# The second routed mixture: ranked and scattered block by block, its late chains placed tile by tile

## The edit

- The first three ranking parts become one block each (`ROUTED_PARTS`: four parts in place of three). The gate of block 0 moves into the attention of block 2, that of block 1 to the beginning of block 3; their scatters (8 indirect DMAs each) are issued after units (2, 2) and (3, 1) in place of 16 in a row in the last block. TensorE waits for three parts and the first table before the mixture.
- The last block's output, norm, gate, ranks and the next layer's projections are placed by tile `n`, not by step `k`.
- Each group's tiles are finished at the group's end (`ends_group`): the last hidden transposes, down projections and stores of group 0 come before the first tile of group 1.
- The sum of block 0 and the projections of layer 4 move some tiles earlier; the norm and transpose of block 1 move into the first scores of layer 4.
- In layer 4, GpSimd issues the gather of block 2 after the first `shift` and that of block 3 after the `shift` of unit (0, 3).

ScalarE's copies move with the rest and are cut from the diff, as are some waits and choices of PSUM bank.

```diff
@@ -167,17 +167,21 @@
...
-ROUTE_LOGITS_AT, ROUTE_GATES_AT = {(0, 1): 0, (0, 2): 1, (2, 9): 2}, {(0, 4): (0, 0), (1, 8): (0, 1), (1, 10): (0, 2),
-                                                                    (2, 10): (1, 0), (3, 2): (1, 1), (3, 4): (1, 2)}
-ROUTE_EXP_AT, ROUTE_RANK_AT, ROUTE_SLOTS_AT, ROUTE_TABLE_AT = {(0, 5): 0, (3, 0): 1}, {(2, 2): 0, (3, 7): 1}, {(2, 3): 0, (3, 8): 1}, {(2, 5): 0}
-LAST_AO_STEP, LAST_Y_STEP, LAST_SUM_STEP, LAST_NORM_STEP, LAST_XT_STEP, LAST_LOGITS_STEP, LAST_GATES_STEP, LAST_RANK_STEP = 0, 1, 1, 2, 3, 4, 4, 7
-SUM_STEP, NORM_STEP, XT_STEP = {19: 0, 21: 1}, {20: 0, 22: 1}, {21: 0, 23: 1}
-PE_PREP_STEP, DVE_PREP_STEP, ACT_PREP_STEP = 22, 22, {22: ["q", "k"], 23: ["q1", "k1"]}
+ROUTE_LOGITS_AT = {(2, 1, 6): 0, (3, 0, 1): 1, (3, 2, 9): 2}
+ROUTE_GATES_AT = {(2, 1, 7): (0, 0), (2, 1, 10): (0, 1), (2, 2, 2): (0, 2), (3, 0, 2): (1, 0), (3, 0, 5): (1, 1), (3, 0, 8): (1, 2),
+                  (3, 2, 10): (2, 0), (3, 3, 2): (2, 1), (3, 3, 4): (2, 2)}
+ROUTE_EXP_AT = {(2, 1, 8): 0, (3, 0, 3): 1, (3, 3, 0): 2}
+ROUTE_RANK_AT, ROUTE_SLOTS_AT, ROUTE_TABLE_AT = {(2, 2, 5): 0, (3, 1, 6): 1, (3, 3, 7): 2}, {(2, 2, 6): 0, (3, 1, 7): 1, (3, 3, 8): 2}, (3, 1, 9)
+LAST_AO_TILE, LAST_Y_TILE, LAST_SUM_TILE, LAST_STATS_TILE, LAST_NORM_TILE, LAST_XT_TILE, LAST_LOGITS_TILE = 0, 1, 1, 2, 4, 6, 7
+LAST_GATES_TILES, LAST_EXP_TILE, LAST_RANK_TILE, LAST_SLOTS_TILE, LAST_TABLE_TILE = {8: 0, 9: 1, 11: 2}, 8, 12, 13, 15
+SUM_TILE, STATS_TILE, NORM_TILE, XT_TILE = {34: 0, 44: 1}, {35: 0, 45: 1}, {37: 0}, {38: 0}
+PE_PREP_TILE, DVE_PREP_TILE, ACT_PREP_TILE = {40: 0, 41: 1, 42: 2}, {43: 2}, {40: ["q"], 41: ["k"], 42: ["q1"], 44: ["k1"]}
+SECOND_NORM_ITEM, SECOND_XT_ITEM = 2, 6
 START_ROUTED_SUM, START_ROUTED_STATS, START_ROUTED_NORM, START_ROUTED_XT, START_ROUTED_OUT = (
-    {(1, 2): 2, (2, 5): 3}, {(1, 3): 2, (2, 6): 3}, {(1, 8): 2, (3, 1): 3}, {(2, 2): 2, (3, 4): 3}, {(2, 3): 2, (3, 5): 3})
+    {(1, 2): 2, (3, 1): 3}, {(1, 3): 2, (3, 2): 3}, {(1, 9): 2, (3, 7): 3}, {(2, 2): 2, (3, 9): 3}, {(2, 3): 2, (3, 10): 3})
 BEFORE = {L1_MOE: 0, L2_MOE: 2}
@@ -194,7 +198,12 @@
...
-ROUTED_PARTS = [(0, 0, GROUP_TILES), (1, 0, NT), (1, NT, GROUP_TILES)]
+ROUTED_PARTS = [(b // GROUP_BLOCKS, b % GROUP_BLOCKS * NT, (b % GROUP_BLOCKS + 1) * NT) for b in range(NB)]
+def ends_group(k):
+    return k % PAIRS == PAIRS - 1
...
@@ -774,10 +783,9 @@
...
                 n0 = norm_index(p, b)
+                rstd(n0, LN_EPS)
                 if p == L2_GQA:
-                    wait(var_ready, n0 + 1)
                     g.tensor_copy(blk(X1, b), YB[:, :, :].rearrange("p a b -> p (a b)")).then_inc(x_saved, 1)
-                rstd(n0, LN_EPS)
@@ -886,23 +894,14 @@
...
                         post_save(p - 1, NB - 1)
-                    if L == 3 and is_first(b):
-                        if gg == 0:
-                            gather(p - 1, 2)
-                        if gg == 1:
-                            post_root(p - 1, 2)
-                            gather(p - 1, 3)
-                        if gg == 2:
-                            post_save(p - 1, 2)
-                            post_root(p - 1, 3)
-                        if gg == 3:
-                            post_save(p - 1, 3)
+                    if L == 3 and is_first(b) and gg in (1, 3):
+                        post_root(p - 1, 2 + gg // 2)
+                    if L == 3 and is_first(b) and gg == 2:
+                        post_save(p - 1, 2)
                     if gg == 1 and end:
...
                         post_save(LAYERS[end[0]]["phase"], end[1])
-                    if gg == 2 and L == 2 and is_last(b):
-                        scatter(L2_MOE, 0)
                     if gg == 2 and ahead:
@@ -910,6 +909,12 @@
...
                         shift(*ahead)
+                    if L == 2 and (b, gg) in ((2, 2), (3, 1)):
+                        scatter(L2_MOE, b - 2)
+                    if L == 3 and is_first(b) and gg == 1:
+                        gather(p - 1, 3)
+                    if L == 3 and is_first(b) and gg == 3:
+                        post_save(p - 1, 3)
                 sequence(L, unit)
@@ -957,17 +962,20 @@
...
                 post_root(LAYERS[BEFORE[p]]["phase"], NB - 1)
-                scatter(p, 1)
                 scatter(p, 2)
+                scatter(p, 3)
                 gather(p, 0)
...
                 gather(p, 1, range(NT, 2 * NT))
+                prep_pool(AFTER[p], 0)
                 post_save(p, 0)
+                for gg in range(3):
+                    place_v(AFTER[p], 0, gg)
                 post_root(p, 1)
-                start_pool(AFTER[p])
                 post_save(p, 1)
                 shift(AFTER[p], 0, 0)
+                gather(p, 2)
...
@@ -1534,14 +1549,14 @@
...
                                 post_norm(p - 1, START_ROUTED_NORM[g, i])
-                        if L == 2 and is_last(b):
-                            if (g, i) in ROUTE_GATES_AT:
-                                part, step = ROUTE_GATES_AT[g, i]
+                        if L == 2:
+                            if (b, g, i) in ROUTE_GATES_AT:
+                                part, step = ROUTE_GATES_AT[b, g, i]
                                 gates(L2_MOE, part, [step])
-                            if (g, i) in ROUTE_SLOTS_AT:
-                                slots(L2_MOE, ROUTE_SLOTS_AT[g, i])
-                            if (g, i) in ROUTE_TABLE_AT:
-                                table(L2_MOE, ROUTE_TABLE_AT[g, i])
+                            if (b, g, i) in ROUTE_SLOTS_AT:
+                                slots(L2_MOE, ROUTE_SLOTS_AT[b, g, i])
+                            if (b, g, i) == ROUTE_TABLE_AT:
+                                table(L2_MOE, 0)
                         if prep:
@@ -1724,24 +1739,26 @@
...
                         v.tensor_tensor(HH[k % 2 * 2 + j], bank[n % 2][:, HID2:2 * HID2], AS[n % 2], ALU.mult).then_inc(hh_ready, 1)
-                    if k == LAST_SUM_STEP:
-                        post_sum(before, NB - 1)
-                        post_stats(before, NB - 1)
-                    if k == LAST_NORM_STEP:
-                        post_norm(before, NB - 1)
-                    if LAST_GATES_STEP <= k < LAST_GATES_STEP + 3:
-                        gates(p, 2, [k - LAST_GATES_STEP])
-                    if k == LAST_RANK_STEP:
-                        slots(p, 2)
-                        dve.drain()
-                        table(p, 1)
-                    if k == DVE_PREP_STEP:
-                        prep_dve(AFTER[p], 0, 2)
-                    if k in SUM_STEP:
-                        post_sum(p, SUM_STEP[k])
-                        post_stats(p, SUM_STEP[k])
-                    if k in NORM_STEP:
-                        post_norm(p, NORM_STEP[k])
+                        if n == LAST_SUM_TILE:
+                            post_sum(before, NB - 1)
+                        if n == LAST_STATS_TILE:
+                            post_stats(before, NB - 1)
+                        if n == LAST_NORM_TILE:
+                            post_norm(before, NB - 1)
+                        if n in LAST_GATES_TILES:
+                            gates(p, 3, [LAST_GATES_TILES[n]])
+                        if n == LAST_SLOTS_TILE:
+                            slots(p, 3)
+                        if n == LAST_TABLE_TILE:
+                            table(p, 1)
+                        if n in SUM_TILE:
+                            post_sum(p, SUM_TILE[n])
+                        if n in STATS_TILE:
+                            post_stats(p, STATS_TILE[n])
+                        if n in NORM_TILE:
+                            post_norm(p, NORM_TILE[n])
+                        if n in DVE_PREP_TILE:
+                            prep_dve(AFTER[p], 0, DVE_PREP_TILE[n])
...
@@ -2053,6 +2070,8 @@
...
                             score(L, 0, 0, i)
+                            if i == SECOND_XT_ITEM:
+                                xt(p - 1, 1, bank[6])
                         pe.wait_ge(ys_ready, GROUPS * QUADS)
@@ -2105,18 +2124,25 @@
...
                         if end and (g, i) == end_at(L, b)["xt"]:
+                            if L == 2 and b > 1:
+                                pe.wait_ge(slots_ready, b - 1)
                             xt(LAYERS[end[0]]["phase"], end[1], bank[6])
...
                             mm(bank[5][:, 0:2], ones[:, :], qa[:, 0, 0:2], start=True, stop=True).then_inc(qm_ready, 1)
-                        if L == 2 and is_last(b):
-                            if (g, i) in ROUTE_LOGITS_AT:
-                                logits(L2_MOE, ROUTE_LOGITS_AT[g, i], bank[6] if g == 0 else bank[1])
-                            if (g, i) in ROUTE_RANK_AT:
-                                if ROUTE_RANK_AT[g, i] == 0:
+                        if L == 2:
+                            if (b, g, i) in ROUTE_LOGITS_AT:
+                                part = ROUTE_LOGITS_AT[b, g, i]
```

(109 more changed lines are left out.)

## The program it belongs to

```python
x = x + einsum('bso,ho->bsh', attn, wo)              # grouped-query attention, HD = 8
h = _rmsnorm(x, ln2_w).reshape(-1, 128)              # T = 2048 tokens
rprobs = softmax(einsum('th,eh->te', h, gate_w))     # E = 8 experts
topw, topi = top_k(rprobs, 2)
topw = topw / sum(topw)
wfull = zeros((T, 8)).at[arange(T)[:, None], topi].set(topw)
for e in range(8):
    g = silu(h @ w13[e, :256].T) * (h @ w13[e, 256:].T)
    out = out + einsum('tf,hf->th', g, w2[e]) * wfull[:, e:e + 1]
x = layernorm(x_in + (x + out))                      # then the attention of layer 4
```

## Baseline

| | before |
|---|---|
| median of 3 runs | 1338.32 us (1337.95 to 1339.88) |
| the profiled execution's own time | 1339.65 us |
| its span in the trace | 1337.7 us, 23806 instructions |
| PE / DVE / ACT / POOL busy | 85% / 66% / 52% / 25% |
| mean granted TensorE clock | 0.932 |

### Profiler output for the unedited kernel

How to read it: one execution, slowest core, us unless ns; L and a number is a source line. 1 busy time by engine, 2 the same in 40 slices (tenths; PEclk the granted TensorE clock), 3 DMA queues, 4 the chain that set the end, 5 groups by cost and what they waited for, 6 DMA issues and landing times.

```text
span 1337.7 us, 23806 instructions
## 1 busy us (share of the span) xinstructions
PE 1131.4 (85%) x7746; PEld 585.4 (44%) x7746; DVE 878.3 (66%) x2426; ACT 699.1 (52%) x1291; POOL 337.4 (25%) x634
## 2 busy tenths in 40 slices
PE   3346899999899999899999999995879568999886
PEld 1222223223355566545445555552556223455445
DVE  5876778787556556767677787775333457668746
ACT  2221676767653444366556666664535244666543
POOL 3332212210020020213313332315225244232112
PEclk7575999999999999999999999998889688999999
DMA  9613322311000020133332412210223221221001
GB/s 286 248 77 107 108 55 99 109 44 37 2 0 1 1 101 25 30 120 104 102 97 69 174 36 80 70 34 34 76 64 95 91 84 29 80 80 47 2 1 32
DMA packets 83811, 98.02 MB, mean 73 GB/s; under 512 B 7435, under 2 KB 71796, under 8 KB 83450
## 3 DMA queue, kind: packets, MB, share of 16 engines
q1 hardware_dynamic: 75562, 89.30, 21.0%
q0 software_dynamic: 2048, 4.20, 1.0%
q10 hardware_dynamic: 6080, 3.02, 0.8%
HBM read 50.38 MB, written 45.22 MB: 71 GB/s over the span
## 4 chain that ended last, share of the span: by engine, by line
PE 53%; issue 16%; DVE 10%; POOL 7%; DMA 4%; ACT 4%; DVEq 2%; POOLq 1%; SPq 1%; ACTq 0%
PE bank L1997 11%; PE bank L2012 11%; PE bank L1981 9%; PE bank L1962 3%; PE bank L2280 3%; PE bank L2281 3%; PE bank L2293 2%; POOL SHARED L954 2%; PE bank L1999 2%; DMA KS<-scr_k 2%; DVE masked_scores L1477 2%; POOL slots_x L942 2%; DVE M L1480 1%; PE bank L1894 1%; DVE N L1308 1%
## 5 line engine op out<-in xcount | busy, mean ns | idle before, releaser
L1135 ACT ACTIVATE PT<-bank 128x512 f32<-128x512 f32 (+1 forms) x784 | 425.6, 568 | 285.1 <-PE bank L1999 215.7
L1981 PE MATMUL bank<-KS,QS 125*128 125x512 bf16 (+3 forms) x1024 | 310.0, 332 | 32.0 <-DMA KS<-scr_k 11.2
L1997 PE MATMUL bank<-QS,KS 128*128 128x512 bf16 (+3 forms) x1024 | 306.1, 326 | 19.4 <-ACT PT L1135 7.8
L1480 DVE TENSOR_REDUCE M<-bank 128x1 f32<-128x512 f32 (+2 forms) x400 | 257.8, 686 | 87.1 <-PE bank L1981 50.4
L1477 DVE CUSTOM_DVE_ANT_0 masked_scores<-bank,maskw 128x384 bf16<-128x384 f32 (+1 forms) x384 | 229.7, 622 | 108.6 <-PE bank L1981 101.2
L2012 PE MATMUL bank<-PT,VA 128*32 128x512 f32 (+3 forms) x2048 | 214.2, 490 | 1.3 <-ACT PT L1135 1.0
L1997 PEld LDWEIGHTS bank<-QS,KS 128*128 128x128 bf16 x1024 | 99.7, 99 | 228.5 <-ACT PT L1135 153.0
L1999 PE MATMUL bank<-identb,maskw 128*128 128x128 bf16 x768 | 149.3, 221 | 0.0
L1981 PEld LDWEIGHTS bank<-KS,QS 125*128 125x128 bf16 x1024 | 100.7, 99 | 106.4 <-DVE M L1480 27.0
L857 POOL CAST MS<-M 128x16 bf16<-128x16 f32 x64 | 12.6, 197 | 335.4 <-DVE M L1480 335.4
L1999 PEld LDWEIGHTS bank<-identb,maskw 128*128 128x128 bf16 x768 | 75.9, 99 | 21.8 <-issue 8.1
(11 more groups left out here) (285 smaller groups left out, 1681.6 us busy)
## 6 DMA issues: line engine op xcount, KB each, us to landing
scr_q<-PQ SPq DMA_DIRECT2D x48, 384.0 KB
QS<-scr_q SPq DMA_DIRECT2D x64, 288.0 KB
scr_k<-PK SPq DMA_DIRECT2D x24, 384.0 KB
KS<-scr_k SPq DMA_DIRECT2D x32, 288.0 KB
slots_x<-S SPq DMA_DIRECT2D x2, 4096.0 KB, 30.1
QS<-MSB SPq DMA_DIRECT2D x192, 4.0 KB
MW<-in_m_w SPq DMA_DIRECT2D x1, 3072.0 KB, 13.4
S<-slots_x SPq DMA_DIRECT2D x46, 64.0 KB, 1.9
```

What stands on the lines that cost most here:

```text
L1135: a.activation(PT[kt % 2][:, js[0]:js[-1] + 1, q0:T], tiles(bank[st_bank(L, g, i)][:, 0:w * len(js)], len(js)), ACT.Exp, scale=c["scale"]) ...
L1480: v.tensor_reduce(M[g % 2][:, t * GH + js[0]:t * GH + js[-1] + 1], tiles(src[:, 0:kl * len(js)], len(js)), AX_X, ALU.max, negate=True).the ...
L1981: r = mm(s, QS[0:ROWS_SHIFT, g * GH + j, t * P:(t + 1) * P], KS[0:ROWS_SHIFT, kv_slot(L, g, j), 0:kl], start=True, stop=not by_pe)
L1997: r = mm(s, KS[:, kv_slot(L, g, j), kt * P:(kt + 1) * P], QS[:, g * GH + j, T - w:T], start=True, stop=not causal)
```

## Forecast, written ahead of the run

The prediction took TensorE to be either full or waiting for GpSimd around the change. Its terms, 12 + 4 + 8 + 13 - 2 = 35 us, gave 1303 us, with a range of 1287 to 1320 us.

## Measured

The kernel now needs 1.4% less time.

| | before | after |
|---|---|---|
| median, four runs each | 1339.0 us (1337.95 to 1339.88) | 1320.38 us (1318.38 to 1323.67) |
| ratio, 95% interval | | 0.9864 [0.984, 0.9887] |
| span of the profiled execution | 1337.7 us | 1317.1 us |
| mean granted TensorE clock of that execution | 0.932 | 0.947 |

The kernel is 18.6 us faster. 35 us were forecast, and the time lies 0.4 us above the range. Four marks in the two traces cut the 20.6 us by which the spans differ: the last transposes of the attention of layer 3 (`ident,OT`), the first product of the mixture (`MW,PT`), the first product of its group 1, and the first scores of layer 4 (`KS,QS`).

The account below looks back on a forecast made before the run.

Parts of the forecast that it names:

- the first loads: Mixture start: scatters issued earlier by halves leave the first tiles ready, removing TensorE's wait for loads from slots_x, 12 us.
- The price of the added gate and slot work: Attention of layer 3: a fourth gate and slot part on VectorE costs 2 us back, as TensorE waits little for it.
- The chain of the last block and the groups' ends: Mixture up to layer 4: earlier last-block chain and finishing group 0 give 4 us, storing group 0 earlier gives 8 us.
- 4 us up to group 1: Wait for group 1's loads: naming tiles brings the chain some 3 us forward, group 0's finish fits the remaining wait; 4 us.
- 8 us up to layer 4: Before layer 4's scores: group 0 stored first, so gathers, block 0's sum and projections come earlier; 8 us with slow restart.
- Layer 4: Layer 4's first block: splits of maxima no longer stand behind two gathers of 10 us each; 13 us gained.
- The rival named for a slower kernel: Layers 3 and 4: scatters and block 2's gather delay splits, two units wait some 5 us each; about 1345 us, chance 0.04.

## Looking back

### Why the prediction was half right: its direction and the first loads held, the price of the work moved into the attention was more than six times too low

**The main cause of the measured outcome.** The kernel went from 1339.0 to 1320.4 us through two parts of the change, while the third paid nothing. In layer 4, GpSimd splits maxima ahead of its gathers: with the old order alone put back, the ratio rose from 0.9864 to 0.9928, 8.6 us, clear of the intervals. In the mixture, the first scores of layer 4 come 104.9 us after the first product and came 118.6 us after it before; the steps placed by tile and GpSimd's new order beside them are the cause as the traces show it, and neither was undone alone. The third part, ranks and scatters block by block, gave nothing: with it alone undone the ratio was 0.9869. It took 12.8 us of waiting away and made the attention of layer 3 longer by 13.3 us.

**The first loads: right, and paid for in full.** The forecast counted 12 us for tiles that lie ready. The stretch from the end of the attention to the first product did shrink from 14.75 to 1.96 us.

**The price of the added gate and slot work: the step that failed.** The forecast said that VectorE, busy 30.37 of 40 us in that attention, would take a fourth part for 2 us, "as TensorE waits little for it". The attention became 13.3 us longer. Two mistakes are in that step. It counted one added part of the gate, but the change also moved the others: 3.1 us of this work stood ahead of the layer's last row maxima, and 18.9 us do now, while before most of it ran behind them, where it cost TensorE one wait of 3.50 us. These 15.8 us were put into four units in which VectorE had been idle for 11.0 us. And it read idle time as room. VectorE idled there in pieces of 1.6 us at most, waiting for the next scores, while TensorE was busy 39.97 of 40 us: what TensorE loses is hardly made up. A lump of 2.3 or 3.4 us ahead of a reduction holds a bank, and TensorE waits for it (2.47 us at once in the trace); the table's 4.1 us stand ahead of the layer's last maxima, and TensorE waits 5.36 us for their split. With one gate step of 2.35 us repeated for two blocks the attention was 3.1 to 4.9 us longer than in three traces without the repeats. With the scatters moved out of the way of the split that they held up, 10.9 of the 13.3 us were still there, so VectorE is the larger share and GpSimd, whose scatters ahead of splits the forecast's sum put at nothing, the smaller. That the same work in smaller pieces would have cost less was not tried.

The Trainium skill, Perfetto Trace Analysis, Identifying the Most-Contended Engine, takes the occupancy of VectorE for a fair measure of how close that engine is to its limit. Here the measurement decides otherwise: in the four units of the changed kernel VectorE was busy 44.33 of 57.5 us, 13.2 us idle, and 4.7 us of repeated gate work still made the attention 3.1 to 4.9 us longer. The Trainium skill, VectorE: DVE Perf Modes, Rules for kernel authors, advises to have few operations in a chain. The trace agrees: a gate operation on 32 elements a row takes 0.19 us and one on 64 elements 0.22 us, so a gate cut into two parts costs nearly twice.

**The chain of the last block and the groups' ends: right in sum, by other causes.** Forecast were 4 us up to group 1 and 8 us up to layer 4; measured 2.5 and 11.1 us. The first of these is hardly told from nothing: in the other runs that left the tiles as changed the stretch up to group 1 took 50.6 to 53.1 us, and before it took 53.5 us. The forecast hung the 8 us on gathers that start earlier. With the groups overlapped again they start 6.2 us later, and this moved the first scores of layer 4 by only 1.5 us. The traces show another chain. The queries of layer 4's block 0 are written 87.8 us after the first product, in place of 96.4 us, since their steps are placed by tile. GpSimd then takes them up at once, where it did so 5.2 us later before (at 1043.72, for queries written by 1038.51), since the root for block 1's norm stood ahead of them in its queue:

```profile
1037.83 0.68 ACT L1094 ACTIVATE QF<-bank,bqs 128x512 f32<-128x512 f32 x1
```

```profile
1042.69 1.04 POOL L772 TENSOR_TENSOR RSTD<-VE,neg_half 128x4 f32<-128x4 f32 x1 [0.48 <-issue]
1043.72 1.15 POOL L835 TENSOR_TENSOR RA<-QF,PQ 128x512 f32<-128x512 f32 x1
```

After:

```profile
1030.47 1.16 POOL L843 TENSOR_TENSOR RA<-QF,PQ 128x512 f32<-128x512 f32 x1 [4.86 <-ACT QF L1102]
```

The last parts of the keys leave GpSimd 98.0 us after the first product, 98.5 us with the groups overlapped, and 111.1 us before, and TensorE's wait of 7.56 us ahead of the first scores is gone.

**Layer 4: the mechanism right, the size too large.** 13 us were forecast; the traces differ by 7.5 us there, and undoing this part costs 8.6 us. Measured from the first split of layer 4, the fourth came 12.3 us sooner (38.3 against 50.6 us), as forecast. Then 3.7 us were given back up to the sixth. The fifth split now stands behind the gather of block 3, and TensorE waits 2.23 us for it; the unit behind it took 2.1 us longer than before, at a granted clock of 0.85 where it had 1.00. The timeline of GpSimd in the changed kernel shows the gather's end and the fifth split:

```profile
1104.57 0.94 POOL L959 DMA_INDIRECT SHARED<-slots_y,IDXG  x1 [0.30 <-issue]
1105.55 1.28 POOL L801 TENSOR_TENSOR X<-N,RC 128x512 f32<-128x512 f32 x1
1106.77 0.36 POOL L854 COPY VA<-VST 128x32 f32<-128x32 f32 x2
1107.07 0.19 POOL L865 CAST MS<-M 128x16 bf16<-128x16 f32 x1
```

The forecast counted a gather as taken away where it had only been moved to another split. The first split also comes 0.7 us later behind the first scores, which now hold the norm and the transposes of block 1. With the old order alone put back, layer 4 took 279.7 us, 2.7 us more than before the change, so the rest of what the change put into layer 4 seems to cost something; what of it was not tried.

**The sum.** Forecast 12 + 4 + 8 + 13 - 2 = 35 us. The traces have 12.8 + 2.5 + 11.1 + 7.5 - 13.3 = 20.6 us. Of the missing 14.4 us, 11.3 us lie in the longer attention and 5.5 us in layer 4; the other terms gave 2.4 us more than forecast. The rival named for a slower kernel, scatters of ten microseconds that hold up the next units' splits and a gather that holds up the second split of layer 4, had the right place in layer 3 (some 4.8 us for one split), but left out VectorE; in layer 4 that gather was through 1.35 us before the second split's maxima were there.

### What to carry to other kernels

Before work is moved ahead into a saturated loop, add up all of it that moves and set the sum against the idle time of the engine that takes it; then compare each piece with the idle pieces there, and with what the loop's buffers let the saturated engine run ahead, of which a busy share says nothing. Small work behind the loop's last hand-over can cost little (here one wait of 3.50 us) where the same work inside the loop costs nearly its full length, so a wait that is removed by pulling work forward has to be weighed against the place the work is pulled into. When a queue's long item is moved, ask which short item it now stands in front of.

### What the runs showed of the hardware that was not expected

After a run of indirect DMAs, GpSimd's next short chain stops once more, in the kernel before as well (2.59 us behind a gather of layer 4). Behind the last scatter the first cast of the split runs at 889.19, but the second operation starts only at 891.36, after 1.96 us of idle time that nothing in the profile explains; between most other splits that step takes 0.14 us. With the gather order undone it was 3.17 us behind eight gathers, and with the scatters one unit later, where the split came 2.8 us after the last of them, 0.83 us. The code has a `drain` at that place; that it waits for the DMAs is likely, and was not tried.

The same units of the attention ran at different granted clocks from one execution to the next. In the kernel before, the five units from 852.9 to 907.5 have 1.00. In the changed kernel, where TensorE has waits of two to three microseconds in them, the unit from 892.1 to 905.1 has 0.87 in its profile; in the kernel with the old gather order, whose attention is the same code, that unit (895.7 to 909.7) had 0.79. From the first to the last split the attention then took 3.2 us longer (71.3 against 68.1 us). The two levels are 1.2 and 2.4 GHz, so such a mean says that part of the stretch ran at the lower one. That the clock is the whole reason for the 3.2 us was not tried.
